# A relational graph layer: VectorE's selections as tensor_tensor instead of tensor_scalar

### What does this kernel compute?

```python
def reference(x, src, dst, edge_type_32, edge_weight, weight_relation, root):
    h = jnp.maximum(_layernorm(x, axis=-1), 0.0)          # (3125, 128)
    table = jnp.einsum('nd,rdo->rno', h, weight_relation)  # (32, 3125, 128)
    msg = table[edge_type_32, dst] * edge_weight[:, None]  # edge_index = [src, dst]
    out = jax.ops.segment_sum(msg, src, num_segments=3125)
    return x + out + h @ root
```

### Which lines change?

In the branch of the kernel that runs here, the selection is a `tensor_tensor` with two tensor operands, `iota` and the column's targets (one value per partition) broadcast along the row; before, the target was the per-partition scalar operand of a `tensor_scalar`. The comparison, sizes, types and order stay. The other branch (`select` in `long_body`), which does not run on these inputs, stays.

```diff
+            def select_column(c, slot, lo, hi):
+                return nc.vector.tensor_tensor(sel[:, slot, 0:hi - lo], iota[:, lo:hi],
+                                               src_abs[:, c:c + 1].to_broadcast([P, hi - lo]), ALU.is_equal)
+
...
-                        select(c, n % SRING, lo, hi).then_inc(sel_ready, 1)
+                        select_column(c, n % SRING, lo, hi).then_inc(sel_ready, 1)
```

### Where does the old version spend its time?

The page is one execution under the profiler, slowest core; times in us unless marked ns, Lnnn a source line. Parts: engine busy times, 40 slices in busy tenths (PEclk is TensorE's granted clock), DMA queues, the critical chain, the costliest instruction groups (busy, mean ns, idle before and its releaser), DMA issues.

```text
span 676.0 us, 9744 instructions
## 1 busy us (share of the span) xinstructions
PE 600.8 (89%) x3026; PEld 498.1 (74%) x3026; DVE 465.1 (69%) x1156; ACT 459.4 (68%) x781; POOL 443.9 (66%) x433
## 2 busy tenths in 40 slices
PE   2899889967969989999999999999999777898784
PEld 1666557646758878988888899998998666787652
DVE  3799922999915667777776788887978665537553
ACT  1877777743637678878786788988987556555542
POOL 3000007777777777878787777787777777777773
PEclk9999999997979989999999999999999997659765
DMA  9466769984968721111111121211222122212221
GB/s 251 148 242 272 309 247 361 391 325 149 330 209 299 246 83 44 44 49 45 49 41 46 47 56 48 53 40 48 64 52 63 47 60 63 51 50 68 52 66 41
DMA packets 42780, 87.04 MB, mean 129 GB/s; under 512 B 9050, under 2 KB 19528, under 8 KB 42724
## 3 DMA queue, kind: packets, MB, share of 16 engines
q1 hardware_dynamic: 28948, 58.33, 22.9%
q0 software_dynamic: 13312, 27.29, 16.2%
q10 hardware_dynamic: 464, 0.75, 0.4%
HBM read 32.30 MB, written 54.03 MB: 128 GB/s over the span
## 4 chain that ended last, share of the span: by engine, by line
PE 52%; issue 12%; DVE 11%; POOL 9%; DMA 8%; ACT 5%; SPq 1%; POOLq 0%; ACTq 0%; DVEq 0%
PE psum L712 39%; POOL ring L407 9%; DMA ring<-table,ring_idx 5%; PE psum L663 4%; DVE wgt L958 3%; DVE wgt L960 3%; PE psum L665 3%; PE psum L664 3%; ACT stage L531 3%; DVE kept L956 2%; DMA table<-stage 2%; DMA ring<-in_L_gnn_weight_relation 1%; DVE x_sb L818 1%; PE psum L630 1%; PE psum L623 1%
## 5 line engine op out<-in xcount | busy, mean ns | idle before, releaser
L407 POOL DMA_INDIRECT ring<-table,ring_idx x416 | 437.8, 1052 | 196.3 <-issue 175.9
L712 PE MATMUL psum<-sel,m_hi 128*128 128x512 f32 (+37 forms) x844 | 210.6, 352 | 31.2 <-DVE m_lo L971 30.9
L976 DVE TENSOR_SCALAR sel<-iota,src_abs 128x858 fp32r<-128x858 f32 (+59 forms) x319 | 216.2, 678 | 23.5 <-PE psum L712 17.5
L971 DVE SCALAR_TENSOR_TENSOR m_lo<-ring,wgt,m_hi 128x128 fp32r<-128x128 f32 x416 | 136.9, 346 | 122.9 <-ACT m_hi L552 122.1
L712 PE MATMUL psum<-sel,m_lo 128*128 128x512 f32 (+37 forms) x844 | 204.7, 345 | 0.0
L712 PEld LDWEIGHTS psum<-sel,m_hi 128*128 128x128 f32 x844 | 139.2, 202 | 62.5 <-DVE m_lo L971 47.0
L552 ACT ACTIVATE m_hi<-ring,wgt 128x128 fp32r<-128x128 f32 x416 | 139.2, 389 | 61.7 <-DMA ring<-table,ring_idx 59.9
L531 ACT ACTIVATE stage<-psum,rstd 128x1024 f32<-128x1024 f32 (+1 forms) x125 | 117.9, 946 | 75.5 <-PE psum L665 69.9
L712 PEld LDWEIGHTS psum<-sel,m_lo 128*128 128x128 f32 x844 | 141.0, 203 | 13.8
L563 ACT ACTIVATE stage<-iota,src_abs 128x858 f32<-128x858 f32 (+44 forms) x97 | 97.9, 1009 | 53.7 <-PE psum L712 53.5
L566 ACT ACTIVATE w_hi<-stage,one 128x858 fp32r<-128x858 f32 (+44 forms) x97 | 98.4, 1014 | 3.2
(11 more groups left out here) (101 smaller groups left out, 282.1 us busy)
## 6 DMA issues: line engine op xcount, KB each, us to landing
table<-stage SPq DMA_DIRECT2D x75, 512.0 KB, 4.0
table<-stage SPq DMA_DIRECT2D x50, 256.0 KB, 2.1
ring<-table,ring_idx POOLq DMA_INDIRECT x416, 2.7
x_sb<-in_x SPq DMA_DIRECT2D x3, 512.0 KB, 6.9
ring<-in_L_gnn_weight_relation SPq DMA_DIRECT2D x3, 512.0 KB, 6.9
out<-x_sb SPq DMA_DIRECT2D x6, 256.0 KB
ring<-in_L_gnn_weight_relation SPq DMA_DIRECT2D x2, 256.0 KB, 5.3
limit<-limits ACTq DMA_DIRECT2D x1, 416.0 KB, 7.0
```

Of the source, the lines that this page charges most:

```text
L407: nc.gpsimd.indirect_dma_start(out=rows[:, s, :], out_offset=None, in_=from_rows, in_offset=bass.IndirectOffsetOnAxis(ap=ring_idx[:, s:s + ...
L712: last = nc.tensor.matmul(acc[:, a:e], part[:, c % MRING, :], chosen[:, a - lo:e - lo], start=False, stop=False, skip_group_check=True)
L971: nc.vector.scalar_tensor_tensor(m_lo[:, u % MRING, :], ring[:, bass.ds((slot + u) * FEAT, FEAT)], wgt[:, bass.ds(t + u, 1)], m_hi[:, u % ...
L976: return nc.vector.tensor_scalar(sel[:, slot, 0:hi - lo], iota[:, lo:hi], src_abs[:, bass.ds(c, 1)], None, ALU.is_equal)
```

### What were the times without the change?

| What | Before |
|---|---|
| median of three runs | 682.9 us (681.23 to 684.92) |
| the profiled execution: time, span | 677.82 us, 676.0 us |
| TensorE busy | 600.8 us (89%) |
| VectorE busy | 465.1 us (69%) |
| ScalarE busy | 459.4 us (68%) |
| GpSimd busy | 443.9 us (66%) |
| mean granted TensorE clock | 0.927 |

### What was predicted before the run?

Gathers on GpSimd were taken to set the pace overall, VectorE in the middle. Some 35 us of stretch back, less about 10 us of VectorE lateness, gave a 651 us span instead of 676, timed near 656 us, range 638 to 681.

### Did it help?

Slower: a run takes 4.5% more time than it did.

The changed kernel is slower: its time is 1.045 of the time before (95% interval 1.033 to 1.058). The profiled execution took 711.2 us with a span of 709.4 us, against 677.8 us and 676.0 us before. Of four executions two were slow, at 754.0 and 765.3 us, for a reason that is not known (median of all 733.7 us); the ratio and all that follows rest on the two fast ones, at 711.2 and 713.4 us.

A forecast was written before the change was run, and what follows sets the result against it.

The forecast's parts named there:

- expect the new form not to do so: In the main loop, the tensor_tensor selections would not hold up GpSimd's gathers; some 35 of 46 us of stretch come back.
- 46 us of stretch: On GpSimd, 416 gathers average 1,052 ns against 0.94 us undisturbed; about 46 us, read as held up by tensor_scalar selections.
- the cost on VectorE: In VectorE's 319 selections, the 858-wide one goes from 693 ns to about 1,050, adding about 112 us in all.
- gathers bound the end and their stretch is worth tens of microseconds: GpSimd's gathers set the pace over the whole; some 35 of their 46 us of stretch come back.
- the 35 us of the sum: Part of the gathers' 46 us of stretch on GpSimd expected back; the rest was put down to other copies.
- The route to a slower kernel: VectorE's queue keeps a tenth idle for ScalarE's results, 1.14 becomes 1.27 us a column, ending at 692 us; slower: 0.14.
- 10 us of lateness of VectorE at the end: VectorE, slower in the middle, finishes late and gives back about 10 us of the gain.

### Why was the prediction wrong?

**The main cause.** The 416 gathers follow each other on GpSimd with 0.30 us between two, so their durations set the end. A `tensor_tensor` selection with both operands in SBUF, the on-chip memory of the kernel's tiles, holds off a gather that starts while it runs, in nearly all cases until a selection ends: in the changed kernel 124 of the 125 gathers of 1.15 us or more in the main loop ended 0.81 to 0.83 us behind the end of a selection. The change made VectorE's selections take 327.7 instead of 216.2 us; the gathers grew from 437.8 to 468.1 us, and that 30.3 us, with 3.1 us of later start, is the whole 33.4 us by which the span grew. With the targets of all but the first 34 selections moved to PSUM, the memory in which TensorE sums, so that the same `tensor_tensor` has one operand in SBUF, the gathers fell to 406.2 us and the kernel took 649.5 us, 0.955 of the kernel before, although the selections took 325.4 us. With the targets back in SBUF and the rest of that edit kept, it took 713.8 us.

The Trainium skill, page "SBUF — State Buffer", section "Who interferes with whom", states that a VectorE instruction with two SBUF inputs contends with a GpSimd instruction that reads SBUF, and that one with at most one SBUF input outside the two-port modes does not. The runs agree: the gathers took 468.1 us with both operands of every selection in SBUF, and 406.2 us with one of them in PSUM.

**The step that failed: "expect the new form not to do so".** The prediction read the 46 us of stretch in the gathers before as the old selections holding them up, and took it that the new form would not; 35 us were to come back. The first half stands: with every second old selection made twice, the gathers grew from 437.8 to 491.5 us. The second half was wrong: in place of 35 us less, the gathers took 30.3 us more. The prediction rested it on one gather of 0.94 us beside a `tensor_tensor` of 0.69 us. But that gather had started at 114.34 us and the `tensor_tensor` at 114.52 us, behind 23.98 us of idle VectorE: the gather was first. A held gather ends 0.82 us behind the selection that held it, and an undisturbed one takes 0.94 us, so by estimate a gather can be held only up to some 0.12 us after its start; this one was 0.18 us old. In the changed kernel's trace it is the gathers that start while a selection runs that are held, such as the one from 286.10 us, which took 1.58 us. A single pair in which the supposed victim came first says nothing of the other order.

**Right: the cost on VectorE.** The prediction put the 858-wide selection at about 1,050 ns and VectorE's extra time at 112 us, from the durations of a `tensor_tensor` of 208 and one of 1,024 elements in the kernel before. Measured were 1,043 ns and 327.7 - 216.2 = 111.5 us.

**Right in the mechanism, for another kernel: gathers bound the end and their stretch is worth tens of microseconds.** With the targets in PSUM, where a selection does not hold them, the kernel took 649.5 us; the prediction had 656 us for a `tensor_tensor` that it thought harmless. In that kernel 406.2 - 416 x 0.94 = 15 us of stretch remain, so 437.8 - 406.2 = 31.6 us came back, near the 35 us of the sum. The `m_lo` instructions still read two tensors in SBUF there, for 134.9 us in pieces of 0.34 us; what part of the 15 us is theirs was not measured.

**The route to a slower kernel was the wrong one.** The prediction put 10 us of lateness of VectorE at the end into its sum, and saw the danger in more of it, at 692 us, a figure that it does not work out. Behind the last gather 11.2 us pass to the end in both kernels, so none of this lateness shows there. The kernel with the targets in PSUM has VectorE just as occupied and is faster than before, so lateness of VectorE is not what cost the time. What the prediction lacked was the link from VectorE's new form back to GpSimd.

### What carries over to other kernels?

Where GpSimd issues indirect DMAs on the path that sets the end, look at where the operands of VectorE's instructions beside it lie, not only at how long they take: a second SBUF operand moved to PSUM was worth 713.8 - 649.5 = 64 us here at the same VectorE time. To judge whether one engine's instruction holds off another's, look for pairs in which the suspected holder started first. Before a VectorE instruction is made longer, see how much pause the engine has in the densest stretch (59.2 of 80 us busy before, 80 of 80 after): the longest gather, of 11.17 us, fell where it had none. Whether pauses would have helped was not tested.

### What was not expected of the hardware?

In the changed kernel 124 of 125 held gathers ended 0.81 to 0.83 us behind the end of a selection, 97 of them without any pause of VectorE while they ran. With the old selections there are two such times: of the 80 gathers of 1.15 us or more in the main loop of the kernel before, 55 ended 0.80 to 0.83 us behind the end of a selection and 25 ended 0.11 to 0.13 us behind it. What a gather waits for at these two places no run shows.

A few wait through many instructions: 11.17 us in the changed kernel, 8.33 us in the kernel with every second old selection made twice, and 94.42 us in the one execution with the selections in two halves, where the gather ended 0.81 us after VectorE's first pause began. The 11.17 us and the 8.33 us ended without a pause. What decides whether the end of an instruction lets a gather through stays open.
